# A four-stage transformer kernel: transposes three slots behind their scores, and projections from high and low parts

**Profile.** How to read it: one execution, slowest core, us unless ns; L and a number is a source line. 1 busy time by engine, 2 the same in 40 slices (tenths; PEclk the granted TensorE clock), 3 DMA queues, 4 the chain that set the end, 5 groups by cost and what they waited for, 6 DMA issues and landing times. The chain is left out here.

```text
span 1153.0 us, 20107 instructions
## 1 busy us (share of the span) xinstructions
PE 986.4 (86%) x6024; PEld 615.2 (53%) x6024; DVE 775.1 (67%) x2421; ACT 643.5 (56%) x1418; POOL 488.8 (42%) x590
## 2 busy tenths in 40 slices
PE   3999999967999999868998989898998988861596
PEld 1444444436888888733454545555455544551485
DVE  4577767728989988855885977588676887343021
ACT  1366566534777777614665657655665566540253
POOL 3033232211222222111566756765567667733154
PEclk9999999966999999958899999999899989885698
DMA  3000000007000000000000000000000000004640
GB/s 84 1 2 1 1 1 1 2 14 234 20 18 18 27 18 9 1 0 1 2 1 1 1 1 2 1 2 1 2 1 1 1 1 2 1 1 147 229 135 13
DMA packets 23415, 28.80 MB, mean 25 GB/s; under 512 B 3340, under 2 KB 19729, under 8 KB 23328
## 3 DMA queue, kind: packets, MB, share of 16 engines
q1 hardware_dynamic: 21168, 24.53, 6.9%
q0 software_dynamic: 1728, 3.17, 0.8%
q10 hardware_dynamic: 432, 0.01, 0.0%
HBM read 20.57 MB, written 8.04 MB: 25 GB/s over the span
## 5 line engine op out<-in xcount | busy, mean ns | idle before, releaser
L1104 POOL TENSOR_SCALAR probs<-probs,rinv 128x128 f32<-128x128 f32 (+3 forms) x256 | 274.7, 1086 | 177.9 <-DVE rinv L983 177.8
L1051 ACT ACTIVATE pt<-psum 128x128 f32<-128x128 f32 (+3 forms) x256 | 104.0, 437 | 163.1 <-PE psum L856 162.1
L977 DVE CUSTOM_DVE_ANT_0 probs<-psum,adj 128x128 f32<-128x128 f32 (+3 forms) x256 | 122.2, 478 | 77.7 <-PE psum L846 61.7
L1042 ACT ACTIVATE probs<-probs,rowmin 128x128 f32<-128x128 f32 (+3 forms) x256 | 141.0, 558 | 10.6 <-DVE rowmin L977 10.6
L856 PE MATMUL psum<-ident,probs 128*128 128x128 f32 x640 | 114.6, 300 | 36.0 <-POOL probs L1104 35.6
L856 PEld LDWEIGHTS psum<-ident,probs 128*128 128x128 f32 x640 | 71.1, 146 | 110.8 <-POOL probs L1104 83.2
L535 ACT ACTIVATE pT<-psum 128x1024 f32<-128x1024 f32 (+3 forms) x128 | 89.9, 702 | 65.5 <-PE psum L365 63.9
L846 PE MATMUL psum<-k_sb,q_sb 64*128 64x256 f32 (+3 forms) x512 | 118.5, 517 | 7.6 <-DVE rowmin L977 7.5
L474 DVE TENSOR_REDUCE top<-psum 128x2 f32<-128x256 f32 (+3 forms) x128 | 101.9, 817 | 24.9 <-PE psum L353 24.7
L966 DVE MAX8 top<-w 128x8 f32<-128x131 f32 (+3 forms) x208 | 103.1, 496 | 4.6
L872 PE MATMUL psum<-pt,v_sb 128*64 128x128 f32 x1280 | 103.1, 292 | 0.0
(11 more groups left out here) (242 smaller groups left out, 1945.0 us busy)
## 6 DMA issues: line engine op xcount, KB each, us to landing
s_wb<-in_w_all SPq DMA_DIRECT2D x15, 514.5 KB, 4.3
sorted_x<-blank SPq DMA_DIRECT2D x1, 3870.0 KB, 20.4
s_xg<-sorted_x SPq DMA_DIRECT2D x15, 258.0 KB, 5.7
m_w1s<-in_w SPq DMA_DIRECT2D x16, 128.0 KB, 2.0
m_w2s<-in_w SPq DMA_DIRECT2D x16, 128.0 KB, 2.2
x_tok<-in_x SPq DMA_DIRECT2D x4, 256.0 KB, 4.0
bv<-in_b_v SPq DMA_DIRECT2D x1, 512.0 KB, 4.6
wq<-in_wq SPq DMA_DIRECT2D x1, 512.0 KB, 4.3
```

The costliest lines, as they stand in the source:

```text
L977: dve.tensor_tensor_reduce(probs[:, k, 0:K], s_bank[h][:, 0:K], adj[:, OFF[i]:OFF[i] + K], 1.0, FLOOR, ALU.add, ALU.min, rowmin[:, k:k + 1 ...
L1042: act.activation(probs[:, k, 0:K], probs[:, k, 0:K], ACT.Exp, bias=rowmin[:, k:k + 1], scale=-1.0, accum_out=rsum[:, k:k + 1]).then_inc(ex ...
L1051: act.activation(pt[:, (2 * n + h) % 4, 0:K], t_bank[h][:, 0:K], ACT.Copy).then_inc(pt_ready, 1)
L1104: pool.tensor_scalar(probs[:, k, 0:K], probs[:, k, 0:K], rinv[:, k:k + 1], None, ALU.mult).then_inc(normed, 1)
```

**Timings so far.**

| what | value |
| --- | --- |
| time, median of 3 runs | 1154.94 us (1152.27 to 1158.31) |
| profiled execution: its own time, and its span | 1154.76 us, 1153.0 us |
| TensorE (PE) busy | 986.4 us, 86% of the span |
| VectorE (DVE) busy | 775.1 us, 67% |
| ScalarE (ACT) busy | 643.5 us, 56% |
| GpSimd (POOL) busy | 488.8 us, 42% |
| TensorE's granted clock, mean | 0.915 of full speed |

**Reference program.**

```python
x = x + _L0_attn_ref(_layernorm(x), ...)
x = x + _L0_ffn_ref(_layernorm(x), ...)
x = x + _L1_attn_ref(_layernorm(x), W_attn, b_attn, W_proj, b_proj)
x = x + _L1_ffn_ref(_layernorm(x), ...)

def _L1_attn_ref(x, W_attn, b_attn, W_proj, b_proj):
    qkv = x @ W_attn.T + b_attn
    q, k, v = jnp.split(qkv, 3, axis=-1)          # 16 heads of 64
    att = jnp.einsum('bhqd,bhkd->bhqk', q, k) * (1.0 / math.sqrt(hd))
    att = jnp.where(causal[None, None], att, neg_inf)
    S = jnp.where(keepS[None], jnp.maximum(att[:, 0], 0.0), 0.0)
    S_shifted = jnp.roll(S, 1, axis=-2).at[:, 0, :].set(0.0)
    FF = jnp.cumsum(S_shifted, axis=-2)
    att = att - FF[:, None]
    ...                                           # keep: the smallest FF of each row, and the diagonal
    att = jnp.where(keep[:, None], att, neg_inf)
    y = jax.nn.softmax(att, axis=-1) @ v
    return y.transpose(0, 2, 1, 3).reshape(B, T, H * hd) @ W_proj.T + b_proj
```

**Modification.** The projection weights of the second attention are split, once, into a part rounded to float32r (high) and the float32r remainder (low), by GpSimd at the end of the first expert layer. The transposed input is split in the same way, the high part by ScalarE as it leaves PSUM and the low part by VectorE. Each projection then sums three float32r products: high by high, low by high, high by low. The transposes run three steps behind their scores and the products with the values four steps, with ten probability buffers in place of eight. Half of the first sequence's q and k products and two of its four decay sums move from FIRST to the first four steps. The working arrays of the ranking are packed more tightly.

```diff
-            PR = 8
+            PR = 10
+            TURN_LAG = 3
+            PV_LAG = 4
...
-            OUT_AFTER = 12
+            OUT_AFTER = 13
...
-                if l in V_LATE:
+                if b == 0:
+                    if l < 4:
+                        out += [("q", 0, 4 + l), ("k", 0, 4 + l)]
+                    if l < 2:
+                        out.append(("dec", 0, 2 + l))
+                    if 4 <= l < 7:
+                        out += [("v", 0, 2 * l - 6), ("v", 0, 2 * l - 5)]
+                elif l in V_LATE:
                     out.append(("v", b, 2 + V_LATE.index(l)))
...
-            FIRST = [("x", 0, 0), ("q", 0, 0), ("k", 0, 0)]
-            for i in range(NT):
-                FIRST += [("rs", 0, i)]
-            for i in range(NT):
-                FIRST += [("dec", 0, i), ("q", 0, i + 1), ("k", 0, i + 1)]
-            for p in range(NT + 1, PAIRS):
+            FIRST = [("x", 0, 0), ("q", 0, 0), ("k", 0, 0)] + [("rs", 0, i) for i in range(NT)] + [("dec", 0, 0)]
+            for p in range(1, 4):
                 FIRST += [("q", 0, p), ("k", 0, p)]
-            FIRST += [("v", 0, 0), ("v", 0, 1)]
+            FIRST += [("dec", 0, 1), ("v", 0, 0), ("v", 0, 1)]
...
                     elif kind == "q":
-                        pe.wait_ge(f_act, act_no["x", b, 0])
-                        mm = pe.matmul(bank[:], wq[:, j, :], xb[:], start=True, stop=True)
+                        pe.wait_ge(x_split, b + 1)
+                        pe.matmul(bank[:], wq1_hi[:, j, :], xb_hi[:], start=True, stop=False)
+                        pe.matmul(bank[:], wq1_lo[:, j, :], xb_hi[:], start=False, stop=False)
+                        mm = pe.matmul(bank[:], wq1_hi[:, j, :], xb_lo[:], start=False, stop=True)
...
                 def pe_program(pe):
                     pe.wait_ge(w_loaded[1], 64)
+                    pe.wait_ge(w1_split, 3)
...
-                        if 2 <= n < NS + 2:
-                            pe_turn(pe, n - 2)
-                        if 3 <= n < NS + 3:
-                            pe_pv(pe, n - 3)
+                        if TURN_LAG <= n < NS + TURN_LAG:
+                            pe_turn(pe, n - TURN_LAG)
+                        if PV_LAG <= n < NS + PV_LAG:
+                            pe_pv(pe, n - PV_LAG)
...
+                def dve_split_x(dve, use):
+                    dve.wait_ge(f_act, act_no[use])
+                    dve.tensor_tensor(xb_lo[:], fill_bank(use)[:], xb_hi[:].bitcast(F32),
+                                      ALU.subtract).then_inc(x_split, 1)
...
-                    if n >= 4:
-                        dve.wait_ge(turned, 2 * (n - 4) + h + 1)
+                    if 2 * n >= PR:
+                        dve.wait_ge(turned, 2 * n - PR + h + 1)
...
                     if kind == "x":
-                        ins = act.activation(xb[:], bank[:], ACT.Copy)
+                        ins = act.activation(xb_hi[:], bank[:], ACT.Copy)
...
-                        if 2 <= n < NS + 2:
+                        if TURN_LAG <= n < NS + TURN_LAG:
                             for h in range(2):
-                                act_copy(act, n - 2, h)
+                                act_copy(act, n - TURN_LAG, h)
...
+                        pool.wait_ge(w_loaded[1], 64)
+                        parts = list(zip((wq1_hi, wk1_hi, wv1_hi), (wq1_lo, wk1_lo, wv1_lo), attn_weights[1]))
+                        for hi, lo, raw in parts:
+                            pool.tensor_copy(hi[:], raw[:]).then_inc(w1_high, 1)
+                        for n, (hi, lo, raw) in enumerate(parts):
+                            pool.wait_ge(w1_high, n + 1)
+                            pool.tensor_tensor(lo[:], raw[:], hi[:].bitcast(F32),
+                                               ALU.subtract).then_inc(w1_split, 1)
```

More of the change, by code:

```diff
@@ L115, in build @@
         attn_weights = [
-            [sb("wq0", [P, 4, P]), sb("wk0", [P, 4, P]), sb("wv0", [P, C]), sb("wo0", [P, 1, C])],
-            [sb("wq1", [P, H // 2, P]), sb("wk1", [P, H // 2, P]), sb("wv1", [P, H * D1]), sb("wo1", [P, H * D1 // P, C])],
-        ]
+            None,
+            [None, None, None, sb("wo1", [P, H * D1 // P, C])],
+        ]
+        wq1_hi = sb("wq1_hi", [P, H // 2, P], F32R)
+        wk1_hi = sb("wk1_hi", [P, H // 2, P], F32R)
+        wv1_hi = sb("wv1_hi", [P, H * D1], F32R)
         w_loaded = [sem("w_loaded0"), sem("w_loaded1")]
+        wq1_lo = sb("wq1_lo", [P, H // 2, P], F32R)
+        wk1_lo = sb("wk1_lo", [P, H // 2, P], F32R)
+        wv1_lo = sb("wv1_lo", [P, H * D1], F32R)
+        w1_high = sem("w1_high")
+        w1_split = sem("w1_split")
         def load_attention(sp, layer):
@@ L190, in attention0 @@
             D0 = C // H
-            wq, wk, wv, wo = attn_weights[0]
             def fills_at(s):
@@ L234, in s_ @@
                     return at.enter_context(nc.semaphore(f"{name}_0"))
+                wq, wk, wv, wo = attn_weights[0] = [sbt("wq", [P, 4, P]), sbt("wk", [P, 4, P]), sbt("wv", [P, C]),
+                                                    sbt("wo", [P, 1, C])]
                 st = sbt("st", [P, T, 6])
@@ L661, in attention1 @@
             ROUNDS = (KEEP + PAD) // 8
-            PR = 8
+            PR = 10
+            TURN_LAG = 3
+            PV_LAG = 4
+            WOFF = [OFF[i] + PAD * i for i in range(NT)]
             SCALE = -1.0 / math.sqrt(D1)
-            wq, wk, wv, wo = attn_weights[1]
+            wo = attn_weights[1][3]
             V_LATE = (0, 1, 2, 3, 4, 5)
@@ L733, in attention1 @@
                 xn = sbt("xn", [P, NT, C])
-                xb = sbt("xb", [P, N])
+                xb_hi = sbt("xb_hi", [P, N], F32R)
+                xb_lo = sbt("xb_lo", [P, N], F32R)
                 q_sb = sbt("q_sb", [P, 2, PAIRS, N])
@@ L745, in attention1 @@
                 rl = sbt("relu", [P, TOT])
-                w0 = sbt("w0", [P, NT, N + 8])
-                w1 = sbt("w1", [P, NT, N + 8])
+                w0 = sbt("w0", [P, TOT + PAD * NT])
+                w1 = sbt("w1", [P, TOT + PAD * NT])
                 top = sbt("top", [P, NT, 8])
@@ L760, in attention1 @@
                 x_biased = s_("x_biased")
+                x_split = s_("x_split")
                 filled = s_("filled")
@@ L789, in fill_free @@
                         old = order[k - 2]
-                        if old[0] in BY_DVE:
+                        if old[0] == "x":
+                            pe.wait_ge(x_split, old[1] + 1)
+                        elif old[0] in BY_DVE:
                             pe.wait_ge(f_dve, dve_no[old])
@@ L803, in pe_fill @@
                     elif kind == "q":
-                        pe.wait_ge(f_act, act_no["x", b, 0])
-                        mm = pe.matmul(bank[:], wq[:, j, :], xb[:], start=True, stop=True)
+                        pe.wait_ge(x_split, b + 1)
+                        pe.matmul(bank[:], wq1_hi[:, j, :], xb_hi[:], start=True, stop=False)
+                        pe.matmul(bank[:], wq1_lo[:, j, :], xb_hi[:], start=False, stop=False)
+                        mm = pe.matmul(bank[:], wq1_hi[:, j, :], xb_lo[:], start=False, stop=True)
                     elif kind == "k":
-                        pe.wait_ge(f_act, act_no["x", b, 0])
-                        mm = pe.matmul(bank[:], wk[:, j, :], xb[:], start=True, stop=True)
+                        pe.wait_ge(x_split, b + 1)
+                        pe.matmul(bank[:], wk1_hi[:, j, :], xb_hi[:], start=True, stop=False)
+                        pe.matmul(bank[:], wk1_lo[:, j, :], xb_hi[:], start=False, stop=False)
+                        mm = pe.matmul(bank[:], wk1_hi[:, j, :], xb_lo[:], start=False, stop=True)
                     elif kind == "v":
                         kb, half = divmod(j, 2)
-                        pe.wait_ge(f_act, act_no["x", b, 0])
-                        mm = pe.matmul(bank[:], xb[:, kb * P:(kb + 1) * P], wv[:, half * 512:(half + 1) * 512],
-                                       start=True, stop=True)
+                        pe.wait_ge(x_split, b + 1)
+                        tok = slice(kb * P, (kb + 1) * P)
+                        cols = slice(half * 512, (half + 1) * 512)
+                        pe.matmul(bank[:], xb_hi[:, tok], wv1_hi[:, cols], start=True, stop=False)
+                        pe.matmul(bank[:], xb_hi[:, tok], wv1_lo[:, cols], start=False, stop=False)
+                        mm = pe.matmul(bank[:], xb_lo[:, tok], wv1_hi[:, cols], start=False, stop=True)
                     elif kind == "rs":
@@ L930, in dve_drain @@
                             dve.wait_ge(adj_ready, (b - 1) * NT + j + 1)
-                        ins = dve.scalar_tensor_tensor(out=w0[:, j, 0:K], in0=bank[:, 0:K], scalar=-1.0,
+                        ins = dve.scalar_tensor_tensor(out=w0[:, WOFF[j]:WOFF[j] + K], in0=bank[:, 0:K], scalar=-1.0,
                                                        in1=causal[:, N - K:N], op0=ALU.mult, op1=ALU.add)
@@ L953, in dve_rank @@
```

(33 more changed lines are left out.)

**Estimate beforehand.** The prediction took TensorE to set the pace in the second attention. Lag 25, products 24 and run-up 6, less 3 of costs, made 52 us; less 8 for VectorE, 44 us gained: 1111 us, range 1094 to 1132.

**After the run.** The kernel now needs 4.6% less time.

The changed kernel took 1099.95 us (median of 4 runs, 1098.18 to 1110.39) against 1155.1 us for the kernel before (four runs): a ratio of 0.9541, with a 95% interval of 0.9475 to 0.9606, so 55 us faster. The profiled execution took 1098.54 us.

What follows compares the result with a forecast made beforehand.

Steps and rivals of the forecast that it cites:

- TensorE sets the pace, and its transposes wait for GpSimd: Second attention layer: TensorE busy 37.62 of 40 us, idle mostly as transposes await GpSimd's probabilities, 35.6 us in 50 waits.
- About 25 of those 35.6 us come back: Second attention's transposes: one more step of lag, two to three microseconds, recovers about 25 us of waits for GpSimd.
- Some wait stays near the end, where GpSimd is busy for 31.26 of 40 us: End of the last batch: the rest of the 35.6 us stays, as two full-width probabilities cost GpSimd about a TensorE step.
- Products by parts give 24 us (0.25 us each, times 96): Second attention's projections: three rounded products take 0.8 us against 1.06 us plain, saving 24 us over 96 products.
- 3 us for this and one more step at the end: Attention costs: one more drain step at the end and VectorE's subtraction ahead of each batch's products, together 3 us.
- The weight split runs where GpSimd idled and costs nothing: End of the expert layer: GpSimd's weight split fills idle time and should end before the products begin; no cost counted.
- The shorter run-up gives about 6 us net: Before the first score: eight products, two decay sums and a 4.1 us VectorE wait go, work returns later; 6 us net.
- VectorE comes close to setting the pace, 8 us off: Attention stretches with ranking: VectorE, busy 35.01 of 40 us, nearly sets the pace, so 8 us come off the gain.

**Why the prediction was right, and which of its terms were not.**

The main cause is the deeper lag. Added to the kernel before without the split products and the shorter list, it took the time from 1156.8 to 1109.5 us (4.0 of the 47.3 us by an earlier copy of the input that went with it); taken out of the changed kernel, it brought 1099.95 back to 1141.67. The rest is the shorter list of work ahead of the first score, 14 us; the products by parts gave nothing in all. The forecast's range, 1094 to 1132 us around 1111, held 1099.95, but that is partly luck: its errors cancelled.

- *TensorE sets the pace, and its transposes wait for GpSimd: right.* This wait fell from 35.6 to 0.7 us with one more step of lag.
- *About 25 of those 35.6 us come back: mis-sized; the lag measured 43.5 us in the steps.* Net of 12.7 us of new waits for VectorE, idle time fell by 22.0 us with the lag alone, near the 25. The forecast left out that TensorE's busy time would shrink: 443.3 to 421.8 us for as many recorded matmuls, 13.6 us of it in the transposes. A part of that is the clock. In the kernel before it fell to 0.50 behind a stretch with gaps, and a product then took 2.08 us in place of 1.12. Over the steps the mean clock rose from 0.94 to 0.96 with the lag alone, and from 0.96 to 0.99 where the lag was added last: (1 - clock) times the stage's length is 30 against 18 us, and 19 against 4, so some 12 to 15 us of full-speed time in either pair, an estimate. Another part is that a transpose that waits stands alone: two took 0.33 us each with 0.25 us between, against 0.44 for a pair without a wait, and 49 waits fewer make at most some 11 us by this price. The two estimates may overlap and are not separated. No run held the clock while it changed the waits, so this share is read from traces and not isolated.
- *Some wait stays near the end, where GpSimd is busy for 31.26 of 40 us: wrong.* Only 0.7 us stayed in all. The forecast took a step for two to three microseconds; the 128 steps took 493.8 us in the kernel before, 3.9 each on average, more than the longest wait of 2.7 us.
- *Products by parts give 24 us (0.25 us each, times 96): failed.* One does take less, but 0.88 against 1.06 us and not 0.8, since the change of type shows twice, at 0.1 us each. Putting plain products back made the steps only 7.3 us longer, where 0.18 us times the 86 products that run in the steps would make 15. TensorE's busy time in the steps did differ by 13.2 us, but 5.9 of them came back as idle time: VectorE is busy for 81% of the steps, and a TensorE that is done sooner waits more. What the products gain is spent elsewhere: 7.3 us in the expert layer and 3.7 us in the run-up, where the products wait for VectorE's low part of the input (the forecast had 3 us for this and one more step at the end). Plain products took 1095.99 us, 4 us less than the change.
- *The weight split runs where GpSimd idled and costs nothing: failed.* GpSimd did idle, and the split was over in time, at 479.3 us for products that began at 505.6. But VectorE was not idle: a cast and two subtractions took 8.02 us beside the split in place of 1.72, and TensorE, which needed the results, stood idle for 4.4 us and then ran at a mean clock of 0.60 and 0.55 in two stretches of 4 us. The expert layer grew from 231.6 to 238.7 us. The Trainium skill, "SBUF — State Buffer", section "Who interferes with whom", has the two engines share a port pair that one instruction holds to its end; the trace agrees, since the cast and the subtractions end right after GpSimd's instructions.
- *The shorter run-up gives about 6 us net: mis-sized, 14.0 us.* The old list put back into the changed kernel made the run-up 16.4 us longer and the steps only 1.2 us shorter. The first steps treat the narrowest tile and wait on VectorE (5.0 of the 7.5 us that TensorE waited for the row minimum in the kernel before fell between 534 and 560 us, in its first steps), so eight products and two sums moved there mostly fill gaps. The clock differed too: in the first eight steps it was 1.00 with them and 0.60 with the old list, and those steps took 25.4 and 24.1 us.
- *VectorE comes close to setting the pace, 8 us off: right in kind, mis-sized.* TensorE's waits for its row minimum rose by 14.6 us, from 7.5 to 22.1.

In sum, 25 for the lag should have been 43.5, 24 for the products about -4, and 6 for the run-up 14, with 4 more for the earlier copy of the input, which the forecast did not have: some 57 us, where the medians give 55. The 43.5 and the -4 already hold the waits for VectorE and the costs that the forecast took off as terms of their own.

**What to carry to other kernels.**

A chain over several engines that came back one step too late cost more here than the waits shown, 43.5 us against 35.6: count as well what the gaps do to TensorE's clock, and try one more step of lag before cheaper matmuls. Before moving work to an idle GpSimd, look at what VectorE does at that moment, not only at whether GpSimd has time. Moving work out of a serial run-up into steps in which TensorE waited anyway was close to free, 1.2 us against 16.4.

**What the runs showed of the hardware.**

- A short stretch with gaps (2.72 of 4 us busy, the longest gap 1.27 us) was followed by about ten microseconds at a granted clock near 0.5, though TensorE had work almost throughout.
- A VectorE cast of 0.43 us took 2.60 us, and a pair of subtractions of 1.29 us took 5.42 us, next to GpSimd subtractions of 2.4 to 2.8 us.
- Three float32r products of 512 columns took 0.88 us up to the next instruction, one plain fp32 product 1.06 us, both at full clock.
